# Splitting h into a high and a low part on ScalarE and VectorE instead of VectorE and GpSimd

**Trace summary.** How to read it: one execution, slowest core, us unless ns; L and a number is a source line. 1 busy time by engine, 2 the same in 40 slices (tenths; PEclk the granted TensorE clock), 3 DMA queues, 4 the chain that set the end, 5 groups by cost and what they waited for, 6 DMA issues and landing times. The chain is left out here.

```text
span 2872.2 us, 46921 instructions
## 1 busy us (share of the span) xinstructions
PE 2646.5 (92%) x14600; PEld 2284.7 (80%) x14600; DVE 2520.1 (88%) x5467; ACT 1092.3 (38%) x2187; POOL 1184.6 (41%) x1287
## 2 busy tenths in 40 slices
PE   3799999998999999999998999989999998999988
PEld 2678788787888878788787887878888787887877
DVE  6888989898898989989889898988989889898974
ACT  2443434333343433433433443333334433343332
POOL 2443434444344443444434444443444434444331
PEclk8899999999999999999999999999999999999999
DMA  3111101011010111101111011010101111011000
GB/s 121 38 38 34 45 27 48 27 41 45 27 48 27 41 37 34 45 31 38 37 34 45 27 48 34 34 45 27 48 27 41 38 38 41 31 38 37 30 16 23
DMA packets 72865, 109.70 MB, mean 38 GB/s; under 512 B 4288, under 2 KB 37056, under 8 KB 72640
## 3 DMA queue, kind: packets, MB, share of 16 engines
q1 hardware_dynamic: 72640, 106.71, 11.2%
HBM read 73.14 MB, written 33.55 MB: 37 GB/s over the span
## 5 line engine op out<-in xcount | busy, mean ns | idle before, releaser
L808 POOL TENSOR_TENSOR h_lo<-h,h_hi 128x512 fp32r<-128x512 f32 x512 | 712.1, 1401 | 596.9 <-DVE h_hi L571 538.6
L330 PE MATMUL O<-w_hi,t_hi 128*128 128x512 f32 x2048 | 800.2, 391 | 1.4 <-DVE t_lo L647 1.2
L330 PE MATMUL O<-w_lo,t_hi 128*128 128x512 f32 x2048 | 798.4, 390 | 0.0
L330 PE MATMUL O<-w_hi,t_lo 128*128 128x512 f32 x2048 | 798.1, 390 | 0.0
L330 PE MATMUL T<-a_hi,h_hi 128*128 128x256 f32 x1536 | 463.5, 302 | 98.3 <-DVE t_lo L647 76.5
L571 DVE CAST h_hi<-h 128x512 fp32r<-128x512 f32 x512 | 332.1, 669 | 215.2 <-ACT h L520 215.0
L330 PEld LDWEIGHTS O<-w_hi,t_lo 128*128 128x128 f32 x2048 | 384.4, 188 | 81.8
L330 PE MATMUL T<-a_hi,h_lo 128*128 128x256 f32 x1536 | 446.2, 291 | 0.0
L330 PEld LDWEIGHTS O<-w_hi,t_hi 128*128 128x128 f32 x2048 | 386.4, 189 | 74.2 <-issue 2.6
L330 PE MATMUL T<-a_lo,h_hi 128*128 128x256 f32 x1536 | 445.2, 290 | 0.0
L330 PEld LDWEIGHTS O<-w_lo,t_hi 128*128 128x128 f32 x2048 | 385.8, 188 | 71.2
(11 more groups left out here) (83 smaller groups left out, 4291.5 us busy)
## 6 DMA issues: line engine op xcount, KB each, us to landing
x_in<-x SPq DMA_DIRECT2D x64, 512.0 KB, 3.3
out<-act_out SPq DMA_DIRECT2D x64, 512.0 KB, 2.8
a_raw<-adj_t SPq DMA_DIRECT2D x64, 256.0 KB, 2.8
a_rows<-adj SPq DMA_DIRECT2D x64, 256.0 KB, 2.7
xs<-w_all SPq DMA_DIRECT2D x7, 512.0 KB, 4.8
t_mean<-w_all SPq DMA_DIRECT2D x3, 512.0 KB, 4.5
v_rows<-a_vecs SPq DMA_DIRECT2D x1, 512.0 KB, 5.4
bias_rows<-bias SPq DMA_DIRECT2D x1, 256.0 KB, 8.3
```

Of the source, the lines that this page charges most:

```text
L330: last = nc.tensor.matmul(psum, s, m, start=(start and n == 0 and i == 0), stop=(stop and n == len(pairs) - 1 and i == 2))
L808: nc.gpsimd.tensor_tensor(h_lo[:, b, m], h[:, b, m], h_hi[:, b, m].bitcast(F32), ALU.subtract).then_inc(h_lo_ready, 1)
```

**Old kernel.**

| what | value |
|---|---|
| median of 3 executions | 2874.55 us (2872.74 to 2878.08) |
| span of the profiled execution | 2872.2 us |
| TensorE busy (matmul) | 2646.5 us, 92% |
| VectorE busy | 2520.1 us, 88% |
| ScalarE busy | 1092.3 us, 38% |
| GpSimd busy | 1184.6 us, 41% |
| mean granted clock of TensorE | 0.982 |

**Task.**

```python
def _layernorm(x, axis=-1, eps=1e-5):
    m = jnp.mean(x, axis=axis, keepdims=True)
    v = jnp.var(x, axis=axis, keepdims=True)
    return (x - m) / jnp.sqrt(v + eps)
...
        Wh = jnp.einsum('bsi,io->bso', hidden_state, W)
        Wh1 = Wh @ a[:OUT_F, :]
        Wh2 = Wh @ a[OUT_F:, :]
        e = Wh1 + jnp.swapaxes(Wh2, 1, 2)
        e = jax.nn.leaky_relu(e, negative_slope=ALPHA)
        attention = jnp.where(adjacent_matrix > 0.5, e, NEG_INF)
        attention = jax.nn.softmax(attention, axis=1)
        h_prime = jnp.einsum('bst,bto->bso', attention, Wh)
        return jax.nn.elu(h_prime)
...
        Ah = A + jnp.eye(A.shape[-1], dtype=A.dtype)[None, :, :]
        dh = jax.lax.rsqrt(jnp.sum(Ah, axis=-1))
        An = dh[:, :, None] * Ah * dh[:, None, :]
        out = jnp.einsum('bnm,bmf,fc->bnc', An, X, kernel) + bias
        return jax.nn.relu(out)
...
        t = jnp.einsum('bnm,bmf->bnf', a, x)
        out = jnp.einsum('bnf,fd->bnd', t, kernel)
        out = jax.nn.relu(out)
        mask = (jnp.sum((x != 0).astype(jnp.float32), axis=-1, keepdims=True) > 0).astype(jnp.float32)
        return out * mask
...
        deg = jnp.sum(adj, axis=-1, keepdims=True)
        agg = jnp.einsum('bij,bjf->bif', adj, x) / jnp.maximum(deg, EPS)
        cat = jnp.concatenate([x, agg], axis=2)
        out = jnp.einsum('bnf,of->bno', cat, W)
        return jax.nn.relu(out)
...
    # each of the four layers, x (64, 256, 512), adj (64, 256, 256), fp32:
    h = jnp.maximum(_layernorm(x, axis=-1), 0.0)
    x = x + _L0_gnn_ref(h, adj, L0_gnn_W, L0_gnn_a)
```

**Patch.** The cast into h_hi moves from VectorE (two instructions of 128x512) to ScalarE (one of 128x1024), behind h there. The subtraction into h_lo moves from GpSimd to VectorE; in the steps of layers 1 to 3 it stands behind VectorE's epilogue `finish`, where the cast stood ahead of it. In layer 0 the cast on ScalarE and the subtraction on VectorE stand behind `gather`, the latter behind `add_mask` too. GpSimd keeps the small operations of the normalisation and the subtraction that ends layer 0. The semaphore h_hi_ready counts one a step instead of two.

```diff
--- before.py
+++ after.py
@@ -355,7 +355,7 @@
                     wait(pe, ht_lo_ready, k.done(1, layers=L3, per=2))
                     wait(pe, h_ready, k.done(per=NT))
                     transpose_h(k, 0)
-                wait(pe, h_hi_ready, k.done(per=NT))
+                wait(pe, h_hi_ready, k.done())
                 if k.layer == 0:
                     wait(pe, p_lo_ready, k.done(layers=L0, per=NT))
                     m_hi, m_lo = p_hi, p_lo
@@ -487,6 +487,11 @@
                 nc.scalar.copy(ht_hi[:, HALF * half:HALF * half + HALF],
                                X[:, 1 - half].rearrange("p (f n) -> p f n", f=HALF)).then_inc(ht_hi_ready, 1)
 
+            def high_part(k):
+                wait(act, t_ready, k.done(2, per=2))
+                wait(act, h_ready, k.done(per=NT))
+                nc.scalar.copy(h_hi[:, k.odd], h[:, k.odd]).then_inc(h_hi_ready, 1)
+
             def exps(k):
                 wait(act, neg_ready, k.done(layers=L0))
                 for m in range(NT):
@@ -525,6 +530,7 @@
                     spread_recip(step(2))
                 if step(2).layer in (1, 2, 3):
                     activate(step(2))
+                    high_part(step(2))
                 if step(-1).valid:
                     finish(step(-1))
                 if step(2).layer == 0:
@@ -533,6 +539,8 @@
                     activate(step(3))
                 if step(1).valid:
                     gather(step(1))
+                if step(3).layer == 0:
+                    high_part(step(3))
                 if step(1).layer == 3:
                     transposed(step(1), 1)
                 if step(3).valid:
@@ -564,11 +572,11 @@
                 nc.vector.tensor_copy(v_rows[:], X[:]).then_inc(v_ready, 1)
                 dve.wait_ge(v_ready, 1)
 
-            def high_part(k):
-                wait(dve, t_ready, k.done(2, per=2))
-                for m in range(NT):
-                    wait(dve, h_ready, k.done(per=NT, part=m))
-                    nc.vector.tensor_copy(h_hi[:, k.odd, m], h[:, k.odd, m]).then_inc(h_hi_ready, 1)
+            def low_part(k):
+                wait(dve, h_hi_ready, k.done())
+                for m in range(NT):
+                    nc.vector.tensor_tensor(h_lo[:, k.odd, m], h[:, k.odd, m], h_hi[:, k.odd, m].bitcast(F32),
+                                            ALU.subtract).then_inc(h_lo_ready, 1)
 
             def add_mask(k):
 
@@ -734,10 +742,10 @@
                     statistics(step(3))
                 if step.j == plan.first:
                     weight_vectors()
-                if step(2).layer in (1, 2, 3):
-                    high_part(step(2))
                 if step(-1).valid:
                     finish(step(-1))
+                if step(2).layer in (1, 2, 3):
+                    low_part(step(2))
                 if step(3).layer in (2, 3):
                     statistics(step(3))
                 if step(2).layer == 0:
@@ -747,8 +755,8 @@
                 if step(1).valid:
                     gather(step(1))
                 if step(3).layer == 0:
-                    high_part(step(3))
                     add_mask(step(3))
+                    low_part(step(3))
                 if step(3).layer == 1:
                     statistics(step(3))
                 if step(2).layer == 2:
@@ -799,26 +807,13 @@
                 wait(pool, ln_scale_ready, k.done())
                 nc.gpsimd.tensor_tensor(ln_bias[:, b], ln_neg_mean[:, b], ln_scale[:, b], ALU.mult).then_inc(ln_ready, 1)
 
-            def low_part(k):
-                b = k.odd
-                for m in range(NT):
-                    wait(pool, h_ready, k.done(per=NT, part=m))
-                    wait(pool, h_hi_ready, k.done(per=NT, part=m))
-                    wait(pool, t_ready, k.done(2, per=2))
-                    nc.gpsimd.tensor_tensor(h_lo[:, b, m], h[:, b, m], h_hi[:, b, m].bitcast(F32),
-                                            ALU.subtract).then_inc(h_lo_ready, 1)
-
             for step in periods(pool):
                 if step(3).layer == 0:
                     normalise(step(3))
-                if step(2).layer in (1, 2, 3):
-                    low_part(step(2))
                 if step(-1).valid:
                     finish(step(-1))
                 if step(3).layer in (1, 2, 3):
                     normalise(step(3))
-                if step(3).layer == 0:
-                    low_part(step(3))
                 if step(2).layer == 0:
                     degrees(step(2))
 
```

**Outcome.** Change in run time: -4.8%.

The changed kernel takes 2735.98 us (2735.15 to 2739.05), against 2875.09 us for the kernel before, measured beside it: a ratio of 0.952, 95% interval 0.9508 to 0.9531, or 139.1 us less.

What follows compares the result with a forecast made beforehand. TensorE was taken to set the time, idling mostly for VectorE, which works in program order. About 130 us of waits and 15 us of clock off 2874.55 us gave 2730 us, range 2680 to 2820 us.

Steps and rivals of the forecast that it cites:

- the gain from TensorE's waits: At the gather, TensorE's waits for VectorE to empty T (t_lo, t_mean) were to shrink by about 130 us.
- the gain in its busy time: On TensorE, a little clock was to come back after the stalls (mean granted 0.982), counted as 15 us.
- TensorE waits for VectorE, and that is the ceiling: TensorE, busy 92% of the span, idles mostly for VectorE's t_lo and t_mean; at most 156 us can come back.
- Subtractions in place of casts add 26 us of VectorE's time: VectorE loses 512 casts (332.1 us) and gets 512 subtractions at 700 ns (358 us): 26 us more busy time.
- GpSimd's release gives VectorE about 98 us: Without GpSimd's 712.1 us of subtractions, 128 adds behind VectorE's cast fall from 1464 to 700 ns, giving about 98 us.
- The 215 us wait of VectorE is filled with work: VectorE's wait for ScalarE's h, before its epilogue, is mostly filled as subtractions follow the epilogue: up to 215 us gained.
- The way to the other side: ScalarE's 1039 ns copy delays its epilogue and t_hi casts: 67 us added, 2940 us without gain; slower had chance 0.09.

**Why the prediction was right, and where it was not.**

The time was forecast at 2730 us and came out at 2735.98 us (2875.09 before). The sum behind it was right at its end and wrong in its middle: the gain from TensorE's waits was put 42 us too high and the gain in its busy time 30 us too low, and that these nearly cancel is luck.

**The main cause.** VectorE works in order, and it waited for ScalarE's h ahead of the epilogue of another step. In part of the steps that closed a ring: epilogue, statistics, normalisation, h, its split, next epilogue. Of the 139 us, taking the wait behind the epilogue gave 54 us by itself, and moving the cast to ScalarE and the subtraction to VectorE together gave the other 85 us, which they do only with the wait behind. Part of the 54 us may come from collisions with GpSimd that moved, as VectorE's busy time fell by 73 us with it; where GpSimd does not subtract h, the place of the wait was worth 104 and 165 us, at -15 and +28 us of busy time. That the place of the wait decides is shown by these runs; the ring is read from the trace of a few steps. The runs, by where VectorE's first use of h stands in layers 1 to 3:

| who casts, who subtracts | ahead of the epilogue | behind it, or none | the order is worth |
|---|---|---|---|
| VectorE, GpSimd (kernel before) | 2875.09 us | 2821.43 us | 54 us |
| VectorE, VectorE | 2915.06 us | 2811.50 us | 104 us |
| ScalarE, VectorE (changed kernel) | 2901.43 us | 2735.98 us | 165 us |
| ScalarE, GpSimd | not run | 2829.20 us | |

With the wait ahead, moving the subtraction alone cost 40 us, and moving cast and subtraction together cost 26 us. With the wait behind, the cast's way to ScalarE alone changed the time of the new order by 8 us (2829.20 against 2821.43) and the subtraction's way to VectorE alone by -10 us (2811.50), both some 0.3% and little more than the spread of one kernel's executions (2826.07 to 2833.26 us in the first); both together took off 85 us. TensorE's waits for t_lo and t_mean went with the time: 156.0 us before, 105.8 us with the order alone, 68.2 us in the changed kernel, and 175.5 us there with the order undone. Each of the two without the other leaves VectorE late for TensorE: with GpSimd still subtracting, the dot products of the attention layer took 1714 and 1093 ns in place of 686 and 685, and TensorE waited 66.2 us for them; with both operations on VectorE it carried 227.1 us of casts more.

**TensorE waits for VectorE, and that is the ceiling: right, but mis-sized.** The prediction took 130 us from the two waits of the gather and 15 us from the clock. Those waits fell by 87.8 us (156.0 to 68.2), two thirds of what was forecast, and TensorE's idle time in all by 94.1 us. Its busy time fell by 44.7 us, three times the 15; by the mean granted clock, 0.982 before and 0.991 after, at most some 27 us of that are the clock's (an estimate), and the rest stays open. From 130 to 2640 us of the span the granted clock was 1.00 in the changed kernel (the level of 2.4 GHz throughout), 0.99 before, and 0.98 with the order undone.

**Subtractions in place of casts add 26 us of VectorE's time: right.** It was 28.0 us (332.1 to 360.1).

**GpSimd's release gives VectorE about 98 us: too small.** The add behind the cast gave 99.7 us (182.5 to 82.8), as forecast. The prediction left out the mask of the attention layer (96.8 to 26.6 us, 70.2) and the dot products (217.3 to 175.5 us, 41.8). VectorE's busy time fell by 211.7 us where 72 were forecast. Subtracting on GpSimd once more beside the changed kernel, with its result unread and the bias left out for room, raised VectorE's busy time by 468 us and the time to 3188.27 us, so this mechanism is shown. The Trainium skill, "SBUF — State Buffer", section "Who interferes with whom", says that a VectorE instruction with two SBUF inputs contends with a GpSimd instruction that reads SBUF, and that one with at most one SBUF input, outside the two-port modes, does not. The trace agrees: in the changed kernel the subtraction of two SBUF tiles took 684 ns as a rule and up to 1779, while in the kernel before the t_lo subtraction with one input from PSUM stayed within 671 to 692 ns, though 157 of its 384 lay almost wholly beside a GpSimd subtraction. The cast (406 to 1507 ns in the kernel before) and the mask (1512 ns) have one SBUF input and were stretched too; no run here shows which mode they were in.

**The 215 us wait of VectorE is filled with work: the step that failed.** VectorE's idle time rose from 352.1 to 425.0 us; 280.4 us of waits on ScalarE replaced the old ones. Yet the order paid, by letting epilogues run beside h and its copy: with the subtraction set ahead of the epilogue again and nothing else changed, VectorE was busy 2280.2 us, less than in the changed kernel, and the kernel took 2901.43 us. The prediction counted VectorE's microseconds as one pool; the kernel with the subtraction given back to GpSimd and the cast on ScalarE has the same sum (2304.8 against 2308.4 us) and is 93 us slower.

**The way to the other side**, the copy ahead of ScalarE's epilogue landing on the path for some 67 us, is partly there: the add of layer 2 now waits 137.6 us for ScalarE's relu, 1.2 us of idle before. With the order alone changed and no copy on ScalarE that wait was 70.9 us, so about half of it, 66.7 us, goes with the copy. The time fell all the same; what taking this wait away would bring was not tried.

The Trainium skill, "Perfetto Trace Analysis", section "Optimizing Scalar/DVE Operations", says that moving work between VectorE and GpSimd might not help, as they share a read port. Moving the subtraction from GpSimd to VectorE cost 40 us with the wait ahead of the epilogue, and took 93 us off once the cast was on ScalarE and the wait was gone from its place (2829.20 to 2735.98 us).

**What to carry to other kernels.**

On an engine that works in order, look first at what stands behind a wait without needing it: the place of one wait was worth 54 to 165 us here, while VectorE's busy time changed by -73, -15 and +28 us. Price GpSimd work by all VectorE instructions that run beside it, not by the one next to it, and expect it to move to others when the order changes. Parts of a change need not add up: here moving the subtraction to VectorE, alone or with the cast to ScalarE, cost 40 and 26 us until VectorE's order was changed too.

**What was not expected of the hardware.**

VectorE instructions of almost no size can suffer as well beside GpSimd's subtraction: the row mask of 128x2 took 151 to 1254 ns in the kernel before and 156 to 164 ns after, and the variance of 128x2 went from a mean of 170 to 488 ns, up to 1149, when the order alone was changed. In the kernel before, 15 of the 64 row masks took 1250 ns or more: each time a GpSimd subtraction had begun about 0.25 us before, and the mask ended within 0.03 us of its end. So a short instruction there can wait out the rest of a 1.3 us subtraction, which costs relatively more than the slowing of a long one.
